# An earlier second load and 22 matmuls of zeros in the first chunks of a fused RWKV and attention kernel

## The diff under test

The load of the second chunk is issued right behind the four loads of the time mix, ahead of the eight others. GpSimd sets a tile of zeros (128 x 512, bf16) first of all. TensorE gets 22 matmuls of that tile, of 512 columns each: 12 before it waits for its first loads, 2 ahead of the first chunk's normalised transposes, 4 behind them, and 2, 1 and 1 at three later places of the first chunks' work. Each writes a bank that the operation behind it overwrites, so nothing that is computed changes.

```diff
@@ SyncE @@
             sp.dma_start(wt[:, 0:W_CP], weights[:, 0:W_CP]).then_inc(s_load_tm, 16)
+            load_x(1)
             sp.dma_start(cst[:, K_CENTRE:K_ALL], consts[:, K_CENTRE:K_ALL]).then_inc(s_load_rest, 16)
...
-            load_x(1); load_x(2); load_x(3); load_x(4); load_x(5); load_x(6); load_x(7); store(0); store(1)
+            load_x(2); load_x(3); load_x(4); load_x(5); load_x(6); load_x(7); store(0); store(1)
@@ GpSimd @@
+            g.memset(zeros[:, :], 0.0).then_inc(s_zero, 1)
             g.memset(xtok[0][:, TILES, :], 0.0).then_inc(s_x0z, 1)
@@ TensorE @@
+            def warm(use, i, n):
+                for _ in range(n):
+                    t.matmul(ps(use, i)[:, :], zeros[:, 0:C], zeros[:, :], start=True, stop=True)
+
+            pe.wait_ge(s_zero, 1)
+            warm("xT", 0, 12)
             pe.wait_ge(s_load_tm, 16 * LOADS_TM)
...
-            tm_xT(0); tm_xT(1); tm_xlT(0); tm_t0T(0); tm_zT(0); tm_t0mm(0); tm_xlT(1); tm_kmm(0); tm_zT(1)
+            tm_xT(0); tm_xT(1); warm("xlT", 0, 2); tm_xlT(0); warm("m0", 0, 4); tm_t0T(0); tm_zT(0); tm_t0mm(0); tm_xlT(1); tm_kmm(0); tm_zT(1)
             pe.wait_ge(s_xTe, 1); tm_vmm(0); pe.wait_ge(s_xTe, 2); tm_rmm(0); pe.wait_ge(s_xlTe, 1); tm_xlT(2)
-            tm_xT(2); pe.wait_ge(s_t0k, 3); tm_xT(3); pe.wait_ge(s_xlTe, 2); tm_kmm(1); tm_rmm(1)
-            pe.wait_ge(s_xTe, 3); tm_vmm(1); pe.wait_ge(s_xTe, 4); setup_bo(); pe.wait_ge(s_v, 1); tm_zT(2)
+            tm_xT(2); pe.wait_ge(s_t0k, 3); tm_xT(3); pe.wait_ge(s_xlTe, 2); warm("k", 1, 2); tm_kmm(1); tm_rmm(1)
+            pe.wait_ge(s_xTe, 3); warm("v", 1, 1); tm_vmm(1); pe.wait_ge(s_xTe, 4); setup_bo(); pe.wait_ge(s_v, 1); warm("zT", 2, 1); tm_zT(2)
```

More of the change, by code:

```diff
@@ L176, in build @@
         s_const = sem("s_const")
+        s_zero = sem("s_zero")
+        zeros = sb("zeros", [128, N], BF16)
         s_hidden, s_b3, s_ident, s_spread = sem("s_hidden"), sem("s_b3"), sem("s_ident"), sem("s_spread")
```

## What the kernel has to compute

```python
# block 1, on x1 = layernorm(x)
kvr = layernorm(x1, g1, b1) @ W_tm                 # C = 128 -> 3C
k, v, r = split(kvr)                               # each mixed with the previous token
y = wkv(time_decay, time_first, k, v)              # linear recurrence over the 512 time steps
a = x1 + sigmoid(r) * y
kk = layernorm(a, g2, b2) @ W_cm                   # C -> 4C, mixed with the previous token
x = x + a + sigmoid(...) * (square(relu(kk)) @ W_cp)

# block 2, on h0 = layernorm(x)
q, k, v = h0 @ in_proj_w.T + in_proj_b             # 16 heads of 8
h = layernorm(h0 + attention(q, k, v) @ out_w.T + out_b)   # attention over the 8 rows
e = max(top2(softmax(h @ router_w.T + router_b)))  # one expert of 8 for each token
x = x + layernorm(h + gelu(h @ w1[e].T + b1[e]) @ w2[e].T + b2[e])
```

## Where the time went without the edit

| | before |
|---|---|
| time, median of 3 (lowest to highest) | 453.23 us (452.73 to 455.48) |
| the profiled execution: time, span | 454.02 us, 452.2 us |
| busy: PE, DVE, ACT, POOL | 371.7, 339.4, 357.2, 160.0 us |
| granted TensorE clock, mean of the span | 0.926 |
| granted clock in 0 to 40, 40 to 50, 50 to 57 us | 1.00, 0.52, 0.50 |
| granted clock in 57 to 68, 68 to 80, 80 to 90, 200 to 452 us | 0.67, 0.72, 0.83, 0.99 |
| DVE and ACT busy in 11 to 20 us | 0.00, 0.00 us |
| load of one chunk | 2 x 128 KB |

### Profiler output for the unedited kernel

One profiled execution on the slowest core, in us unless ns is written; L12 is line 12 of the kernel. 1 busy time (PEld: TensorE's weight loads), 2 busy tenths in 40 slices (PEclk: granted clock), 3 DMA queues, 4 the chain that ended last, 5 costly groups with the idle time before them and its releaser, 6 DMA issues.

```text
span 452.2 us, 4949 instructions
## 1 busy us (share of the span) xinstructions
PE 371.7 (82%) x1326; PEld 194.4 (43%) x1326; DVE 339.4 (75%) x680; ACT 357.2 (79%) x579; POOL 160.0 (35%) x151
## 2 busy tenths in 40 slices
PE   0197177569945959899999999999999999999992
PEld 0164032334312325445545445555455554565540
DVE  4178999999999999846979769689899577562211
ACT  2196999879967688779987797999887977878573
POOL 2014553353135764401434703564127017053100
PEclk9997566899985798899999999999999999999997
DMA  6410000000000000000100001001000100011002
GB/s 209 159 47 24 10 14 23 1 1 23 1 1 0 0 2 0 1 0 1 23 2 1 0 0 25 1 1 23 0 2 0 25 1 0 0 25 24 2 0 46
DMA packets 10352, 8.16 MB, mean 18 GB/s; under 512 B 828, under 2 KB 9812, under 8 KB 10196
## 3 DMA queue, kind: packets, MB, share of 16 engines
q1 hardware_dynamic: 10324, 7.84, 6.4%
HBM read 5.74 MB, written 2.10 MB: 17 GB/s over the span
## 4 chain that ended last, share of the span: by engine, by line
PE 46%; DVE 20%; ACT 16%; issue 9%; POOL 3%; DMA 3%; SPq 2%; DVEq 0%; ACTq 0%; POOLq 0%
PE p L1405 9%; PE p L1390 7%; ACT L462 5%; PE p L1328 3%; PE p L1233 3%; PE p L1336 3%; DMA xtok<-x 3%; PE p L1225 3%; PE p L1317 2%; PE p L1392 2%; PE p L1311 2%; PE p L1358 2%; DVE prod L1102 2%; DVE kk L1033 2%; POOL prod L425 2%
## 5 line engine op out<-in xcount | busy, mean ns | idle before, releaser
L462 ACT ACT_TABLE_LOAD x67 | 86.0, 1283 | 1.9 <-PEq L1598 0.7
L425 POOL TENSOR_TENSOR prod<-prod 128x512 f32<-128x512 f32 (+1 forms) x48 | 71.2, 1500 | 45.2 <-DVE prod L1102 43.8
L1390 PE MATMUL p<-h,w 128*128 128x512 f32 x192 | 68.5, 482 | 0.2 <-ACT attn L688 0.2
L1405 PE MATMUL p<-he,wt 128*128 128x512 f32 x128 | 61.4, 597 | 0.0
L712 ACT ACTIVATE he<-p,be_c 128x512 f32<-128x512 f32 x64 | 42.6, 688 | 11.6 <-PE p L1392 7.6
L1102 DVE TENSOR_TENSOR prod<-p,kv 128x512 f32<-128x512 f32 x64 | 40.1, 683 | 7.4 <-PE p L1358 7.2
L1390 PEld LDWEIGHTS p<-h,w 128*128 128x128 f32 x192 | 35.9, 191 | 18.0 <-issue 12.6
L1311 PE MATMUL p<-xg,wcm 128*128 128x512 f32 x96 | 32.0, 462 | 12.5 <-DVE pr L1094 4.6
L1061 DVE TENSOR_TENSOR prod<-p,kv 128x1024 f32<-128x1024 f32 x32 | 37.3, 1218 | 3.7 <-ACT kv L665 3.6
L429 POOL TENSOR_TENSOR h<-h,h 128x512 fp32r<-128x512 f32 x8 | 10.2, 1273 | 78.4 <-ACT h L693 78.4
L1317 PE MATMUL p<-kk,wt 128*128 128x512 f32 x64 | 32.0, 609 | 5.6 <-DVE kk L1033 5.6
(11 more groups left out here) (207 smaller groups left out, 833.9 us busy)
## 6 DMA issues: line engine op xcount, KB each, us to landing
xtok<-x SPq DMA_DIRECT2D x14, 128.0 KB, 2.9
out<-otok SPq DMA_DIRECT2D x14, 128.0 KB
prod<-setup_only SPq DMA_DIRECT2D x1, 1536.0 KB, 8.1
wt<-weights SPq DMA_DIRECT2D x1, 576.0 KB, 8.2
wt<-weights SPq DMA_DIRECT2D x1, 256.0 KB, 3.5
pen<-penalty_rows SPq DMA_DIRECT2D x1, 256.0 KB, 10.4
xtok<-x SPq DMA_DIRECT2D x2, 126.0 KB
out<-otok SPq DMA_DIRECT2D x2, 126.0 KB
```

What stands on the lines that cost most here:

```text
L425: g.tensor_tensor(a, a, b, ALU.add).then_inc(s_add, 1)
L462: a.preload_act_table_set(functions)
L1390: t.matmul(ps("pre", 8 * j + e)[:, :], w1[:, wp, e * C:e * C + C], h2[j % 2][:, hp, :], start=(wp + hp == 0), stop=False)
L1405: t.matmul(ps("moe", j)[:, :], wt[:, W_2 + e * C:W_2 + e * C + C], he[:, (8 * j + e) % 3, :], start=False, stop=(e == E - 1)).then_inc(s_m ...
```

## A guess before measuring

The prediction took the load queue to bound the kernel at its start: 453.2 less 6.6 for the earlier third chunk's statistics and 0.3 for the warmed TensorE gives 446.3 us, range 443.0 to 450.0.

## Measured

Faster: a run takes 1.5% less time than it did.

| | before | after |
|---|---|---|
| time, median | 453.40 us (4 runs, 452.73 to 455.48) | 446.31 us (4 runs, 445.52 to 447.00) |
| ratio after / before | | 0.9845, 95% interval 0.9822 to 0.9869 |
| profiled execution: time, span | 454.02, 452.2 us | 446.06, 444.3 us |
| busy: PE, DVE, ACT, POOL | 371.7, 339.4, 357.2, 160.0 us | 376.0, 338.8, 357.7, 160.8 us |
| granted clock, mean of the span | 0.926 | 0.917 |

What follows compares the result with a forecast made beforehand.

Steps and rivals of the forecast that it cites:

- The main cause: Kernel start: second chunk's load, behind eight setup loads, lands at 19.06 us; moved, at about 8.5, first chunk some 9 earlier.
- The gain is bounded by the next load: Start: third chunk's load queues behind setup bytes, so VectorE's statistics, ahead of first chunk's k and scans, shift 6.6 us.
- the third chunk's landing: Load queue at the start: setup loads end near 19.1 us, 256 KB take 1.25, landing about 20.4, not 26.95.
- 0.3 us for the warmed TensorE: First chunks' matmuls: zeros raise the clock early, a pair takes 1.02 us, not 1.91; mostly hidden, net gain 0.3.
- The shift at the statistics: VectorE's statistics of the third chunk, which ran at 26.98 us, were to start 6.6 us earlier.
- The length of the zeros: TensorE at the start: 22 zero matmuls at 0.39 us cost 8.6 us, 12 of them before its first load at 6.9.
- The way to a slower end: Later stages meet low clock at another phase, some 15 us more dense work at half speed: 455 us; slower over 1%: 0.03.

## Review

### Why the prediction was right, and which of its terms missed

**The main cause.** The kernel became 7.1 us faster (453.40 to 446.31 us, ratio 0.9845) because the second chunk's load left the end of the setup loads. With that move alone and no zeros the kernel took 447.02 us against 453.91, a ratio of 0.9857 (0.9808 to 0.9907), and on another chip 447.35 beside 446.95 with the zeros. TensorE takes its list in order, and the second chunk's transposes stand in it ahead of the first chunk's normalised input, so a load that landed at 19.06 us held up work that was ready at about 10. From 11 us to that landing no engine ran anything.

**The gain is bounded by the next load, as forecast.** The second chunk landed 10.3 us earlier, but the time fell by 7.1. The prediction said that the third chunk's load would then wait behind the setup bytes, and that VectorE's statistics of it, which stand ahead of the first chunk's k and scans in VectorE's list, would set the shift. They started at 19.84 us instead of 26.98: 7.14 earlier. Two edits hold this. With 1 MB more in the queue, behind the second chunk and ahead of the third, the second landed as before the edit, the statistics came 3.08 us later, and the time was 449.87 us, with a ratio to the kernel before of 0.9915 instead of 0.9845, so 3.2 us more. With the second chunk's load three places further back, it landed 2.0 us later than in the kernel after on the same chip, the statistics came no later (19.12 us against 19.45), and the time was 446.53 against 446.95.

**The term that was mis-sized: the third chunk's landing.** The prediction took the bytes ahead of it to end at 19.1 us and added 256 KB at 209 GB/s, 1.25 us, for 20.4 and a shift of 6.6. The chunk landed at 19.82, 0.76 us behind 19.06. Two readings were off. 209 GB/s is the mean of the first 11.3 us, the idle start included, while the full queue moved 401 GB/s in 13 to 15 us before the change; at that rate 256 KB take 0.65 us, an estimate that gives 19.7. And 19.06 was the second chunk's landing, not that of the setup loads, the last of which landed at 18.40. In the sum it could stand for them, as the same bytes are ahead of the third chunk once the second has moved to the front. In the traces the chunk that stood behind the setup loads landed shortly behind the last load ahead of it, wherever that was:

| kernel | last load ahead landed | chunk landed |
|---|---|---|
| before (the second chunk) | 18.40 | 19.06 |
| the zeros alone (the second chunk) | 18.47 | 19.13 |
| after, two traces | 18.95, 18.77 | 19.82, 19.43 |
| the second chunk three places further back | 18.37 | 19.10 |
| the moved load without zeros, two traces | 19.76, 19.59 | 20.60, 20.34 |
| 1 MB more | 22.33 | 22.90 |

The distance is 0.6 to 0.9 us. The landing itself moves by 1.5 us (19.10 to 20.60) between traces with the same bytes ahead, more than the 0.6 us by which the forecast was off, and why is not known. In the first trace after the change the landing hung on the last parts of the load: 30 of the 32 completions that the third chunk's load posts had come by 18.20 us, the last setup load completed at 18.95, and the chunk's last two completions came at 19.50 and 19.81. The Trainium skill bears on this in "DMA: Bandwidth & Descriptors", section "Queues, rings and completion order": on each DMA engine descriptors are consumed in ring order, and an engine's semaphore increment lands only after every earlier write of that engine. The order of these completions agrees with that, the chunk's last two behind the last one of the setup loads; which DMA engines posted them the trace does not tell.

**The term that can't be told: 0.3 us for the warmed TensorE.** With the zeros, the first pair of long matmuls took 1.02 us instead of 1.91. But it ran while VectorE waited for the third chunk, and from there to the first chunk's state the chain of waits holds no matmul: 30.77 us before, 30.78 after. So the way that the prediction gave for the 0.3 us is not in the traces. The 22 zeros alone, with the load where it was, gave 452.86 us against 453.91, ratio 0.9979 (0.9954 to 1.0004), and beside the moved load 446.95 against 447.35 on one chip. Each leans the zeros' way, none is clear of noise, and neither 0.3 us nor nothing is ruled out. Their cost was not quite hidden either: alone, they went with a granted clock of 0.60 in 38 to 41 us where it had been 0.89, 16 small matmuls took 2.78 us instead of 1.93, and VectorE's next stage came 0.60 us later.

**Where luck helped.** The forecast of 446.3 us met the median of 446.31 closer than its parts allow. The shift at the statistics was 0.5 us larger than forecast, the 0.3 us is not shown, the later stages moved the shift between 5.9 and 7.9 us, and the same kernel, measured again, had a median of 446.95.

**The length of the zeros.** The twelve early ones took 4.92 us, 0.41 each against the 0.39 used in the sum, and ended at 6.23 us, ahead of TensorE's first load at 6.75. The Trainium skill, "TensorE: Matmul & The Clock Gate", section "Wait — 56ns, not 53.3ns?", gives 426.7 ns from start to start for 512 columns at 1.2 GHz. In the trace after the change the weight loads between these matmuls start at 2.14, 2.57 and 3.00 us, 0.43 apart, so it agrees.

**The way to a slower end was real and small.** The prediction named stages that meet the clock's low stretches at another phase. They did: by the first attention scores the shift had shrunk from 7.13 to 5.87 us, and pairs of matmuls that had taken 1.02 us at a full clock took 1.56 and 1.91. By the first output it was 7.63; there four matmuls that had taken 3.28 us at a granted clock of 0.50 took 1.88 at 1.00. From there to the end TensorE is busy nine tenths and more, and the shift ended at 7.91 in the profiled execution. The clock moved the time both ways by one to two microseconds, and did not decide it.

### What to carry to other kernels

Where engines take lists in order, find the load that the first idle stretch waits for, and then the next load behind it in the same queue: the gain of moving the first is bounded by where the second one lands, here 7.1 us of the 10.3 that the first gave. Count that landing from the landing of the last load ahead of it, with the rate that the full queue moves (here 401 GB/s, 0.65 us for 256 KB, and 0.6 to 0.9 us measured) and not with a mean that has idle time in it, and allow for its scatter, here 1.5 us. Matmuls of zeros that warm TensorE can pay only where a matmul is on the chain behind them; measure them alone before keeping them.

### What the hardware showed that was not expected

A load at the end of a full queue can be nearly complete long before it lands: 30 of the third chunk's 32 completions had come by 18.20 us and the last at 19.81, and meanwhile most of the fourth chunk's bytes, issued from 16.96, moved. A chunk's load that was issued 2.9 us later than in the kernel after landed 0.7 us earlier (19.10 against 19.82).

The first stretch of a trace is to be judged by the durations and not by the granted clock. In 3 to 5 us the view says 1.00 in the kernel after, while matmuls of 512 columns follow each other at 0.43 us, the rate of the lower level. In the kernel before it says 1.00 in 23 to 28 us, while a pair of matmuls at 27.03 takes 1.91 us, where a pair of the same shape takes 1.02 at 30.70.
